# A two-layer graph block on eight cores: where the routing weight of a mixture of experts is multiplied in, and which engine adds the bias

## The chip, the cores and the metric

One Trainium2 chip. The same program runs on all 8 cores, each on one of the 8 batch elements, with no exchange between them. The metric is the device time in microseconds of the slowest core; lower is better.

## The reference, cut to what matters

x has 8 batch elements of 1024 rows of 128. A layer norm and a masked attention (4 heads of 32, softmax within chunks of 128 keys) come first, with an output projection, a residual and a second layer norm. The change touches the part behind it, on the layer-normed x:

```python
gate_logits = x_flat @ Wg + bg + bias
topk_vals, topk_idx = jax.lax.top_k(gate_logits, TOP_K)      # 2 of 8 experts
topk_w = jax.nn.softmax(topk_vals, axis=-1)
combine = (jax.nn.one_hot(topk_idx, NUM_EXPERTS, dtype=x.dtype) * topk_w[..., None]).sum(axis=1)
h = jax.nn.relu(jnp.einsum('td,edh->teh', x_flat, W1) + b1)  # hidden 256
y = jnp.einsum('teh,ehd->ted', h, W2) + b2
out = jnp.einsum('ted,te->td', y, combine)                   # and x + out
```

All 8 experts are computed for every row, and the combine weight (zero for six of them) multiplies each.

## The kernel before

Each core holds its 1024 rows as two chunks of 512 (NQ = 2, QC = 512). Each engine has its own instruction stream in an order written out by hand, and the streams are tied by semaphores.

**Attention.** 16 steps (2 chunks by 8 key blocks) run as a software pipeline over TensorE, VectorE (clip), ScalarE (exponentials) and GpSimd (sums of contexts). Chunk 0's normalisations and its router run inside it. Its last steps lie at about 90 to 107 us.

**Router of a chunk.** Residual, two layer norms (stats, centre, norm2, stats, norm3), a transpose of the normalised x, called x2 (turn_x2), the gates, 12 small VectorE steps (choose), a transpose of the 8 weights per row (turn_comb), copied by ScalarE (copy_comb). Chunk 1's router runs between the experts of chunk 0: its steps stand in VectorE's stream between the experts' passes, and its matmuls in TensorE's.

**Experts.** 16 of them (n = 0 to 15: 8 for chunk 0, 8 for chunk 1). Products of float32 precision are made from an upper part (the value rounded to fp32r, TensorE's fast form of float32) and a lower part (the rest): W_hi x_hi + W_lo x_hi + W_hi x_lo. For each expert:
- up(n), TensorE: 2 halves of the hidden size, 3 matmuls each, into PSUM bank pair scores (two pairs in turn). Its b1 is not in it.
- relu(n), ScalarE: relu with b1 as bias, to relu, 2 passes of 128x512.
- weighted(n, k), VectorE: relu times the expert's routing weight, 2 passes. The weight must stand in all 128 partitions. For experts 0 and 1 of a chunk spread_weight makes it by a matmul of 16 rows (combT against pick) in PSUM; for 2 to 7 SP writes the 8 weights to DRAM and reads each back 128-fold (spread).
- upper_hidden(n), ScalarE: weighted rounded to fp32r, hid_hi, 2 passes.
- lower_hidden, GpSimd or VectorE: weighted minus hid_hi, hid_lo. Both halves on GpSimd, or from expert 6 on (and for 3) the second on VectorE.
- down(n), TensorE: 6 matmuls, all of a chunk's 8 experts added up in one bank, pden. The bank starts with the transposed x and b2 weighted by combT (the base, L622 and L625). copy_y copies it in two halves to SBUF, and SP stores them.

TensorE's order in the steady part is up(n + 1), down(n - 2). up(n) waits until relu(n - 2) has read its banks, and down(n) for hid_hi and hid_lo. Three pairs of hid buffers are in use (HIDS = 3).

## Time and profile before

| | us |
|---|---|
| median of 3 runs | 172.99 (171.57 to 177.8) |
| the profiled execution, by the same clock | 172.17 |
| its span on the slowest core (core 4), first to last instruction | 170.3 |
| spans of the 8 cores | 164.6 to 170.3 |
| busy TensorE | 138.4 (81% of the span) |
| busy VectorE | 124.7 (73%) |
| busy ScalarE | 105.0 (62%) |
| busy GpSimd | 81.5 (48%) |
| mean granted TensorE clock, core 4 | 0.909 of full speed |

The profile is of one execution. Its times are microseconds from the first instruction of the core. An engine's busy time is the sum of its instructions, so overlapping matmul records count in full, and a matmul's start relative to the one before is a better measure of its cost than its length. PE is TensorE's matmuls, PEld its weight loads, DVE VectorE, ACT ScalarE, POOL GpSimd, SPq the queue from which SyncE issues DMAs.

### The profile page before, as it was taken

The page shows a single profiled execution, that of the slowest core. Times are in us where ns is not written, and L with a number is a line of the kernel's source. Part 1 is how long each engine was busy: PE and PEld are TensorE (multiplying, and loading weights), DVE is VectorE, ACT ScalarE, POOL GpSimd, SP SyncE. Part 2 cuts the span into 40 slices and gives each one's busy share as a digit, 9 for nine tenths or more (in the row PEclk, how much of TensorE's full clock was granted, in tenths as well). Part 3 has the DMA queues.
Part 4 walks back from the last instruction along what each step waited for, and adds up shares of the span by engine and source line. Part 5 has one row for each costly group of instructions (what it writes and reads, how often), then busy time and mean ns, then how long its engine had stood idle before and what let it go on. Part 6 is the DMA issues. An engine that isn't in the chain of part 4 may idle for free. (4 is left out here: it accounts for less than half of the span.)

```text
span 170.3 us, 2089 instructions; the slowest of 8 cores (164.6 to 170.3 us)
## 1 busy us (share of the span) xinstructions
PE 138.4 (81%) x646; PEld 75.2 (44%) x646; DVE 124.7 (73%) x212; ACT 105.0 (62%) x171; POOL 81.5 (48%) x83
## 2 busy tenths in 40 slices
PE   6439968499977999757956879799199999999992
PEld 6425625122222222312211226578078776778760
DVE  0257796399998885965455639599977985899991
ACT  3123635678859788337727695583664878768751
POOL 7101999000599435150199423266539535244670
PEclk9965999969999999996597899999855999999999
DMA  4699973969600000000000000039200008500001
GB/s 114 131 297 340 331 257 123 243 188 212 220 5 2 4 0 0 0 2 0 0 0 4 0 0 0 5 35 259 80 2 0 0 4 235 195 5 0 0 0 62
DMA packets 6554, 14.28 MB, mean 84 GB/s; under 512 B 752, under 2 KB 1408, under 8 KB 6416
## 3 DMA queue, kind: packets, MB, share of 16 engines
q1 hardware_dynamic: 6256, 13.68, 27.4%
q10 hardware_dynamic: 288, 0.48, 1.5%
q8 instruction: 5, 0.08, 0.3%
q14 instruction: 5, 0.04, 0.1%
HBM read 12.55 MB, written 1.61 MB: 83 GB/s over the span
## 5 line engine op out<-in xcount | busy, mean ns | idle before, releaser
L696 ACT ACTIVATE probs<-clipped 128x1024 f32<-128x1024 f32 x32 | 33.7, 1054 | 26.4 <-DVE clipped L877 26.3
L425 POOL TENSOR_TENSOR hid_lo<-weighted,hid_hi 128x512 fp32r<-128x512 f32 x21 | 29.4, 1413 | 25.3 <-ACT hid_hi L790 25.3
L877 DVE SCALAR_TENSOR_TENSOR clipped<-scores,adj 128x1024 f32<-128x1024 f32 x32 | 38.1, 1214 | 0.3 <-PE scores L480 0.3
L335 POOL TENSOR_TENSOR ctxs<-ctxs,part_ctx 128x512 f32<-128x512 f32 x14 | 17.9, 1278 | 29.4 <-DVE part_ctx L892 29.4
L480 PE MATMUL scores<-stack_q,stack_k 128*128 128x512 f32 x64 | 25.4, 481 | 7.6 <-DVE clipped L877 7.1
L480 PEld LDWEIGHTS scores<-stack_q,stack_k 128*128 128x128 f32 x64 | 10.4, 203 | 35.8 <-DVE clipped L877 20.6
L492 PE MATMUL pden<-probs,ones 128*32 128x512 f32 x128 | 18.8, 659 | 8.1 <-ACT lnden L703 5.2
L782 ACT ACTIVATE relu<-scores,consts 128x512 f32<-128x512 f32 x32 | 20.2, 684 | 7.2 <-PE scores L598 7.1
L504 PE MATMUL pctx<-probs,v 128*32 128x512 f32 x128 | 18.8, 662 | 0.0
L790 ACT ACTIVATE hid_hi<-weighted 128x512 fp32r<-128x512 f32 x32 | 18.4, 632 | 0.1
L892 DVE TENSOR_TENSOR part_ctx<-pctx,rden 128x512 f32<-128x512 f32 x14 | 9.6, 686 | 9.8 <-issue 7.4
L1070 DVE TENSOR_TENSOR weighted<-relu,spread 128x512 f32<-128x512 f32 x24 | 16.3, 727 | 0.2 <-ACT relu L782 0.2
L1078 DVE TENSOR_TENSOR hid_lo<-weighted,hid_hi 128x512 fp32r<-128x512 f32 x11 | 14.0, 1283 | 2.1 <-ACT hid_hi L790 2.0
L598 PE MATMUL scores<-x_hi,w_hi 128*128 128x512 f32 x32 | 13.5, 423 | 0.0
L598 PE MATMUL scores<-x_lo,w_hi 128*128 128x512 f32 x32 | 13.1, 410 | 0.0
L598 PE MATMUL scores<-x_hi,w_lo 128*128 128x512 f32 x32 | 13.1, 410 | 0.0
L631 PE MATMUL pden<-hid_hi,w_hi 128*128 128x512 f32 x32 | 11.5, 442 | 0.0
L634 PE MATMUL pden<-hid_lo,w_hi 128*128 128x512 f32 x32 | 11.1, 420 | 0.1
L340 POOL TENSOR_SCALAR w_hi<-w_raw 128x512 fp32r<-128x512 f32 x8 | 5.8, 730 | 10.2 <-DMA w_raw<-in_w 10.2
L342 POOL TENSOR_TENSOR w_lo<-w_raw,w_hi 128x512 fp32r<-128x512 f32 x8 | 10.3, 1284 | 0.7
L631 PE MATMUL pden<-hid_hi,w_lo 128*128 128x512 f32 x32 | 10.6, 413 | 0.0
L709 ACT ACTIVATE rden<-lnden 128x512 f32<-128x512 f32 x16 | 9.9, 618 | 0.0
(147 smaller groups left out, 199.8 us busy)
## 6 DMA issues: line engine op xcount, KB each, us to landing
adj<-in_adj SPq DMA_DIRECT2D x8, 512.0 KB, 13.8
spread<-comb_rows_dram SPq DMA_DIRECT2D x12, 256.0 KB, 4.9
w_raw<-in_w SPq DMA_DIRECT2D x1, 1024.0 KB, 13.7
stack_k<-qk_parts SPq DMA_DIRECT2D x4, 256.0 KB, 4.1
stack_q<-qk_parts SPq DMA_DIRECT2D x4, 256.0 KB, 5.5
w_raw<-in_w SPq DMA_DIRECT2D x4, 256.0 KB, 7.3
xall<-in_x SPq DMA_DIRECT2D x2, 256.0 KB, 6.1
out_dram<-lnden SPq DMA_DIRECT2D x4, 128.0 KB, 1.8
```

What stands on the lines that cost most here:

```text
L335: pool.tensor_tensor(ctxs[qc][:, :], ctxs[qc][:, :], part_ctx[g % 2][:, :], ALU.add).then_inc(s_add, 1)
L425: pool.tensor_tensor(hid[n % HIDS][1][:, k, :], act_m[n % HIDS][:, k, :], hid[n % HIDS][0][:, k, :].bitcast(F32), ALU.subtract).then_inc(( ...
L480: q = pe.matmul(sc[pair][:, i, :], stack[1][:, h, P * k:P * (k + 1)], stack[0][:, h, QC * qc:QC * (qc + 1)], start=True, stop=True)
L492: q = pe.matmul(pden[DH * h:DH * (h + 1), :], ones[:, :], probs[g % 3][:, h, :], start=True, stop=True)
L504: q = pe.matmul(pctx[g % 2][DH * h:DH * (h + 1), :], v[:, k, DH * h:DH * (h + 1)], probs[g % 3][:, h, :], start=True, stop=True)
L598: q = pe.matmul(sc[n % 2][:, k, :], w[:, e, cols], x[:, :], start=(at == 0), stop=(at == 2))
L631: pe.matmul(pden[:, :], w[:, e, P * k:P * (k + 1)], hi[:, k, :], start=False, stop=False)
L696: act.activation(probs[g % 3][:, heads, :], clipped[g % 2][:, heads, :], ACT.Exp, scale=CLIP / HALF)\
L782: act.activation(act_r[n % 2][:, k, :], sc[n % 2][:, k, :], ACT.Relu, bias=b1[:, e * HC + k:e * HC + k + 1]).then_inc(s_relu, 1)
L790: act.activation(hid[n % HIDS][0][:, k, :], act_m[n % HIDS][:, k, :], ACT.Copy).then_inc(s_hh, 1)
L877: dve.scalar_tensor_tensor(out=clipped[g % 2][:, heads, :], in0=sc[pair][:, :, :], scalar=-HALF, in1=bound[:, qc, k, :].unsqueeze(1).to_br ...
L1070: dve.tensor_tensor(act_m[n % HIDS][:, k, :], act_r[n % 2][:, k, :], weight, ALU.mult)\
```

## The change

- relu's output is no longer multiplied. ScalarE writes the upper part hid_hi straight from the bank (relu, rounded), and VectorE makes the lower part from the same bank in one instruction (max with 0, minus hid_hi). relu, weighted and GpSimd's lower parts are gone; so is the column-wise b1 for ScalarE.
- b1 is added by TensorE: each half of up starts with a matmul of 16 rows, b1_both (8 rows of upper, 8 of lower parts) against sel, of which one column is repeated 512 times. up's semaphore now counts halves.
- down(n) no longer adds up over experts. It fills one of the two pctx banks, VectorE multiplies it by the weight (weigh_y, to one of 4 buffers), and GpSimd adds it to acc (add_y). The very last is added by VectorE in halves.
- base(c) is a step of its own in pden, copied to acc by ScalarE (copy_base).
- All 8 weights of a chunk come by DMA; the spread matmuls and pick are gone. SP waits for weigh_y and no longer for weighted before it overwrites a weight.
- Orders: turn_comb(0) stands ahead of up(1), down(n) directly behind up(n + 1). On VectorE stats2(1) and all behind it stand one or two experts later, behind weigh_y. Stores: chunk 0 whole, chunk 1 in halves.
- Set-up: b1 is loaded behind b2 on SP, and GpSimd splits it (bias_parts) where it made pick.

```diff
+        b1_raw, b1_cut = (x2[0:2 * E, HC * i:HC * (i + 1), :].rearrange("p n d -> p (n d)") for i in range(2))
+        b1_hi = x2s[0:2 * E, 0:HID].bitcast(F32R)
...
-        act_r = [sb(f"relu{i}", [P, HC, QC]) for i in range(2)]
-        act_m = [sb(f"weighted{i}", [P, HC, QC]) for i in range(HIDS)]
+        yw += [sb(f"y_weighted{i}", [P, QC]) for i in range(YWS - 2, YWS)]
         comb_rows = sb("comb_rows", [COMB, QC])[DH:, :]
-        spread = sb("spread", [P, E - SPREAD_PE, QC])
+        spread = sb("spread", [P, E, QC])
...
+            sp.dma_start(b1_raw[:, :], t["b1"]).then_inc(s_b1, 16)
...
-                for e in range(SPREAD_PE, E):
+                for e in range(E):
                     if c == 1:
-                        sp.wait_ge(s_m, HC * (e + 1))
-                    sp.dma_start(spread[:, e - SPREAD_PE, :], t["comb"][e].partition_broadcast(P))\
-                        .then_inc(s_sp[e - SPREAD_PE], 16)
-
-            for c in range(NQ):
-                spread_weights(c)
-            for i in range(2 * NQ):
-
-                c, half = divmod(i, 2)
+                        sp.wait_ge(s_yw, e + 1)
+                    sp.dma_start(spread[:, e, :], t["comb"][e].partition_broadcast(P)).then_inc(s_sp[e], 16)
...
+            def bias_parts():
+
+                pool.wait_ge(s_b1, 16)
+                pool.tensor_scalar(b1_hi[:, :], b1_raw[:, :], 1.0, 0.0, ALU.mult, ALU.add).then_inc(s_b1p, 1)
+                pool.wait_ge(s_b1p, 1)
+                pool.wait_ge(s_low, 2)
+                pool.tensor_tensor(b1_cut[:, :], b1_hi[:, :].bitcast(F32), minus_low[:, :].to_broadcast([2 * E, HID]),
+                                   ALU.mult).then_inc(s_b1p, 1)
+                pool.wait_ge(s_b1p, 2)
+                pool.tensor_tensor(b1_both[:, :], b1_raw[:, :], b1_cut[:, :], ALU.add).then_inc(s_b1p, 1)
+                pool.wait_ge(s_ident, 1)
+                pool.tensor_tensor(sel[:, :], ident[0:2 * E, 0:E], ident[0:2 * E, E:2 * E], ALU.add).then_inc(s_sel, 1)
...
+            def add_y(n):
+
+                c = n // E
+                pool.wait_ge(s_acc_in, c + 1)
+                pool.wait_ge(s_yw, n + 1)
+                if n > 0:
+                    pool.wait_ge(s_acc, n)
+                pool.tensor_tensor(acc[c][:, :], acc[c][:, :], yw[n % YWS][:, :], ALU.add).then_inc(s_acc, 1)
+
+            for n in range(last_expert):
+                if n == 5:
                     lower_x2()
-                lower_hidden(n, 0)
-                if n not in LOWER_BY_DVE:
-                    lower_hidden(n, 1)
+                add_y(n)
...
-                if n >= 2:
-                    pe.wait_ge(s_relu, HC * (n - 1))
                 hi, lo = x2p[c]
                 w_hi, w_lo = w_parts[0]
                 for k in range(HC):
                     cols = slice(P * k, P * (k + 1))
-                    for w, x, at in ((w_hi, hi, 0), (w_lo, hi, 1), (w_hi, lo, 2)):
-                        q = pe.matmul(sc[n % 2][:, k, :], w[:, e, cols], x[:, :], start=(at == 0), stop=(at == 2))
-                q.then_inc(s_up, 1)
-
-            def spread_weight(c, e):
-
-                if e == 0:
-                    pe.wait_ge(s_cT, c + 1)
+                    if n >= 2:
+                        pe.wait_ge(s_hl, HC * (n - 2) + k + 1)
+                    bank = sc[n % 2][:, k, :]
+                    pe.matmul(bank, b1_both[:, cols], sel[:, e:e + 1].to_broadcast([2 * E, QC]), start=True, stop=False)
+                    for w, x in ((w_hi, hi), (w_lo, hi)):
+                        pe.matmul(bank, w[:, e, cols], x[:, :], start=False, stop=False)
+                    pe.matmul(bank, w_hi[:, e, cols], lo[:, :], start=False, stop=True).then_inc(s_up, 1)
+
+            def base(c):
+
+                pe.wait_ge(s_cT, c + 1)
                 if c == 0:
-                    if e == 0:
-                        pe.wait_ge(s_pick, 1)
-                    pe.wait_ge(s_pc, G - 1 + e)
+                    pe.wait_ge(s_res, 2)
                 else:
-                    pe.wait_ge(s_m, HC * (e + 1))
-                pe.matmul(pctx[e][:, :], pick[:, e, :], combT[c][:, :], start=True, stop=True).then_inc(s_cb, 1)
...
+                for i in range(TC):
+                    pe.matmul(pden[:, P * i:P * (i + 1)], xall[:, TC * c + i, :], ident[:, :], start=(i == 0), stop=False,
+                              is_transpose=True)
+                for last, part in enumerate(b2):
+                    q = pe.matmul(pden[:, :], part[:, :], combT[c][:, :], start=False, stop=(last == 1))
+                q.then_inc(s_base, 1)
...
             def down(n):
-                c, e = divmod(n, E)
-                if e == 0:
-                    if c == 0:
-                        pe.wait_ge(s_res, 2)
-                    else:
-                        pe.wait_ge(s_ye, 2 * c)
-
-                    for i in range(TC):
-                        pe.matmul(pden[:, P * i:P * (i + 1)], xall[:, TC * c + i, :], ident[:, :], start=(i == 0), stop=False,
-                                  is_transpose=True)
-                    for part in b2:
-                        pe.matmul(pden[:, :], part[:, :], combT[c][:, :], start=False, stop=False)
+                e = n % E
+                if n < 2:
+                    pe.wait_ge(s_pc, G - 1 + n)
+                else:
+                    pe.wait_ge(s_yw, n - 1)
                 hi, lo = hid[n % HIDS]
                 w_hi, w_lo = w_parts[1]
+                out = pctx[n % 2][:, :]
                 pe.wait_ge(s_hh, HC * (n + 1))
-                for w in (w_hi, w_lo):
+                for at, w in enumerate((w_hi, w_lo)):
                     for k in range(HC):
-                        pe.matmul(pden[:, :], w[:, e, P * k:P * (k + 1)], hi[:, k, :], start=False, stop=False)
+                        pe.matmul(out, w[:, e, P * k:P * (k + 1)], hi[:, k, :], start=(at == 0 and k == 0), stop=False)
                 for k in range(HC):
-                    wait_lower(pe, n, k)
-                    q = pe.matmul(pden[:, :], w_hi[:, e, P * k:P * (k + 1)], lo[:, k, :], start=False,
-                                  stop=(e == E - 1 and k == HC - 1))
+                    pe.wait_ge(s_hl, HC * n + k + 1)
+                    q = pe.matmul(out, w_hi[:, e, P * k:P * (k + 1)], lo[:, k, :], start=False, stop=(k == HC - 1))
                 q.then_inc(s_dn, 1)
 
             up(0)
+            turn_comb(0)
             up(1)
-            turn_comb(0)
             out_project(1)
-            for e in range(SPREAD_PE):
-                spread_weight(0, e)
-            up(2)
-            for n in range(NQ * E + 2):
+            for n in range(NQ * E):
                 if n == 1:
-                    up(3)
-                if 3 <= n < last_expert:
+                    base(0)
+                if n + 1 < NQ * E and n >= 1:
                     up(n + 1)
+                if n == 5:
+                    gates(1)
+                if n == 7:
+                    turn_comb(1)
+                down(n)
                 if n == 4:
                     turn_x2(1)
-                if E <= n < E + SPREAD_PE:
-                    spread_weight(1, n - E)
-                if n >= 2:
-                    down(n - 2)
-                if n == 4:
-                    gates(1)
-                if n == 6:
-                    turn_comb(1)
+                if n == 8:
+                    base(1)
...
-            def relu(n):
-                e = n % E
-                act.wait_ge(s_up, n + 1)
-                if n >= 2:
-                    act.wait_ge(s_m, HC * (n - 1))
+            def upper_hidden(n, k):
+                act.wait_ge(s_up, HC * n + k + 1)
+                if n >= HIDS and k == 0:
+                    act.wait_ge(s_dn, n - HIDS + 1)
+                act.activation(hid[n % HIDS][0][:, k, :], sc[n % 2][:, k, :], ACT.Relu).then_inc(s_hh, 1)
+
+            def copy_base(c):
+                act.wait_ge(s_base, c + 1)
+                act.activation(acc[c][:, :], pden[:, :], ACT.Copy).then_inc(s_acc_in, 1)
+
+            upper_hidden(0, 0)
+            upper_hidden(0, 1)
+            copy_comb(0)
+            for n in range(1, NQ * E):
+                if n == 2:
+                    copy_base(0)
+                if n == 9:
+                    copy_base(1)
                 for k in range(HC):
-                    act.activation(act_r[n % 2][:, k, :], sc[n % 2][:, k, :], ACT.Relu,
-                                   bias=b1[:, e * HC + k:e * HC + k + 1]).then_inc(s_relu, 1)
-
-            def upper_hidden(n):
-                if n >= HIDS:
-                    act.wait_ge(s_dn, n - HIDS + 1)
-                for k in range(HC):
-                    act.wait_ge(s_m, HC * n + k + 1)
-                    act.activation(hid[n % HIDS][0][:, k, :], act_m[n % HIDS][:, k, :], ACT.Copy).then_inc(s_hh, 1)
-
-            def copy_y(c):
-                act.wait_ge(s_dn, (c + 1) * E)
-                for half in range(2):
-                    cols = slice(QC // 2 * half, QC // 2 * (half + 1))
-                    act.activation(ysb[c][:, cols], pden[:, cols], ACT.Copy).then_inc(s_ye, 1)
-
-            relu(0)
-            copy_comb(0)
-            relu(1)
-            for n in range(1, NQ * E + 1):
-                if n == E + 2:
-                    copy_y(0)
-                if n == 4:
-                    copy_x2(1)
-                if n == E - 1:
-                    copy_comb(1)
-                upper_hidden(n - 1)
-                if n == 1:
+                    upper_hidden(n, k)
+                if n == 2:
                     rstd_of(mv2[:, :, :], rstd2[:, :], s_mv2, 2, s_eps2, s_r2)
-                if n < last_expert:
-                    relu(n + 1)
-                if n == 2:
+                if n == 3:
                     rstd_of(mv3[:, :, :], rstd3[:, :], s_mv3, 2, s_eps3, s_r3)
                 if n == 5:
+                    copy_x2(1)
+                if n == 6:
                     exp_difference(1)
-            copy_y(1)
+                if n == 7:
+                    copy_comb(1)
...
-            def weighted(n, k):
+            def lower_hidden(n, k):
+
+                dve.wait_ge(s_hh, HC * n + k + 1)
+                upper, lower = hid[n % HIDS]
+                dve.scalar_tensor_tensor(out=lower[:, k, :], in0=sc[n % 2][:, k, :], scalar=0.0,
+                                         in1=upper[:, k, :].bitcast(F32), op0=ALU.max, op1=ALU.subtract)\
+                    .then_inc(s_hl, 1)
+
+            def weigh_y(n, cols, last):
+
                 c, e = divmod(n, E)
-                if e < SPREAD_PE:
-                    weight = pctx[e][:, :]
+                dve.wait_ge(s_sp[e], 16 * (c + 1))
+                dve.wait_ge(s_dn, n + 1)
+                if n >= YWS:
+                    dve.wait_ge(s_acc, n - YWS + 1)
+                q = dve.tensor_tensor(yw[n % YWS][:, cols], pctx[n % 2][:, cols], spread[:, e, cols], ALU.mult)
+                if last:
+                    q.then_inc(s_yw, 1)
                 else:
-                    weight = spread[:, e - SPREAD_PE, :]
-                if k == 0:
-                    if e < SPREAD_PE:
-                        dve.wait_ge(s_cb, SPREAD_PE * c + e + 1)
-                    else:
-                        dve.wait_ge(s_sp[e - SPREAD_PE], 16 * (c + 1))
-                    if n >= HIDS:
-
-                        dve.wait_ge(s_hh, HC * (n - HIDS + 1))
-                        for half in range(HC):
-                            wait_lower(dve, n - HIDS, half)
-                dve.wait_ge(s_relu, HC * n + k + 1)
-                dve.tensor_tensor(act_m[n % HIDS][:, k, :], act_r[n % 2][:, k, :], weight, ALU.mult)\
-                    .then_inc(s_m, 1)
-
-            def lower_hidden(n):
-
-                dve.wait_ge(s_hh, HC * (n + 1))
-                if n >= HIDS:
-                    dve.wait_ge(s_dn, n - HIDS + 1)
-                dve.tensor_tensor(hid[n % HIDS][1][:, 1, :], act_m[n % HIDS][:, 1, :], hid[n % HIDS][0][:, 1, :].bitcast(F32),
-                                  ALU.subtract).then_inc(s_hl1d, 1)
-
-            residual(1)
+                    q.then_inc(s_yh, 1)
+
             for n in range(NQ * E + 1):
                 if n <= last_expert:
                     for k in range(HC):
-                        weighted(n, k)
-                if n - 1 in LOWER_BY_DVE:
-                    lower_hidden(n - 1)
+                        lower_hidden(n, k)
+                if 1 <= n <= last_expert:
+                    weigh_y(n - 1, slice(0, QC), True)
                 if n == 0:
+                    residual(1)
+                if n == 1:
                     stats2(1)
-                if n == 1:
+                if n == 2:
                     centre(1)
                     norm2(1)
+                if n == 3:
                     stats3(1)
-                if n == 2:
+                if n == 4:
                     norm3(1)
-                if n == 4:
+                if n == 6:
                     for step in range(BEFORE_EXP):
                         choose(1, step)
-                if n == 5:
+                if n == 7:
                     for step in range(BEFORE_EXP, TOP_STEPS):
                         choose(1, step)
+            for half in range(2):
+                cols = slice(QC // 2 * half, QC // 2 * (half + 1))
+                weigh_y(last_expert, cols, half == 1)
+                dve.wait_ge(s_acc, last_expert + half)
+                dve.wait_ge((s_yh, s_yw)[half], (1, NQ * E)[half])
+                dve.tensor_tensor(acc[1][:, cols], acc[1][:, cols], yw[last_expert % YWS][:, cols], ALU.add)\
+                    .then_inc(s_acc, 1)
```

## Rows read from the trace of the kernel before

**Rows 1.** Windows, core 4: span, engines' busy us (instructions), granted clock, DMA share, GB/s.
```profile
120.00:137.00 17.00, 12.98 (x47) 10.54 (x47) 14.72 (x26) 10.49 (x20) 10.67 (x8) 0.70 0.03 10
...
147.00:167.00 20.00, 19.94 (x84) 14.82 (x82) 18.82 (x20) 14.03 (x26) 10.84 (x7) 1.00 0.05 15
```

**Rows 2.** TensorE in order of time (start, length), up of two successive experts, late.
```profile
153.57 0.39 PE L598 MATMUL scores<-x_hi,w_hi 128*128 128x512 f32 x1
...
156.37 0.39 PE L598 MATMUL scores<-x_hi,w_hi 128*128 128x512 f32 x1
```

**Rows 3.** Timeline of TensorE and its weight loads around one spread matmul (L611).
```profile
139.85 0.39 PE L598 MATMUL scores<-x_hi,w_hi 128*128 128x512 f32 x1
...
141.01 0.40 PE L598 MATMUL scores<-x_lo,w_hi 128*128 128x512 f32 x1
141.34 0.18 PEld L611 LDWEIGHTS pctx<-combT,pick 16*128 16x128 f32 x1 [0.37 <-issue]
141.34 0.49 PE L611 MATMUL pctx<-combT,pick 16*128 16x512 f32 x1
...
143.26 0.40 PE L598 MATMUL scores<-x_hi,w_hi 128*128 128x512 f32 x1
```

**Rows 4.** Timeline of TensorE at the base of chunk 1 (16-row weights at L625).
```profile
148.07 0.60 PE L622 MATMUL pden<-ident,xall 128*128 128x128 f32 x4
148.60 0.49 PE L625 MATMUL pden<-combT,b_hi 16*128 16x512 f32 x1
148.94 0.39 PE L625 MATMUL pden<-combT,b_lo 16*128 16x512 f32 x1
149.26 0.74 PE L631 MATMUL pden<-hid_hi,w_hi 128*128 128x512 f32 x2
```

**Rows 5.** Timeline of TensorE: start of the expert stage, and its stall.
```profile
103.52 0.50 PE L598 MATMUL scores<-x_hi,w_hi 128*128 128x512 f32 x1
...
107.86 0.62 PE L536 MATMUL misc<-ident,comb 128*40 128x128 f32 x4 [1.28 <-DVE comb L989]
108.32 1.06 PE L516 MATMUL pden<-consts,ctxs 128*128 128x128 f32 x8
...
119.52 0.39 PE L598 MATMUL scores<-x_lo,w_hi 128*128 128x512 f32 x1
123.73 1.12 PE L523 MATMUL misc<-ident,x 128*128 128x128 f32 x4 [3.82 <-DVE x L935]
...
127.20 1.71 PE L530 MATMUL misc<-consts,x2s 128*128 128x8 f32 x8
...
131.04 0.63 PE L598 MATMUL scores<-x_lo,w_hi 128*128 128x512 f32 x1
131.47 1.05 PE L631 MATMUL pden<-hid_hi,w_hi 128*128 128x512 f32 x2
```

**Rows 6.** VectorE instructions by tile and line: ns min/median/max (one: thrice the same).
```profile
L892 DVE TENSOR_TENSOR part_ctx<-pctx,rden x14: 658/691/693, 41.8 to 105.3; 128x512 f32<-128x512 f32 x14
...
L845 DVE SCALAR_TENSOR_TENSOR q_lo<-pctx,consts,q_hi x1: 751/751/751, 15.2 to 15.2; 128x512 fp32r<-128x512 f32 x1
...
L1078 DVE TENSOR_TENSOR hid_lo<-weighted,hid_hi x11: 678/1459/1786, 127.0 to 164.8; 128x512 fp32r<-128x512 f32 x11
```

**Rows 7.** VectorE: busy us in a window, and two instructions in order of time.
```profile
109.41:136.60 27.19, 24.77 (x55) 0.81 0.25 60
...
115.10 3.10 DVE L926 SCALAR_TENSOR_TENSOR xall<-res,rstd,xall 128x128 f32<-128x128 f32 x4
...
120.62 3.05 DVE L935 TENSOR_SCALAR x<-xall,mv,rstd 128x128 f32<-128x128 f32 x4
```

**Rows 8.** SP's DMA issues in time; and from issue to landing, spread loads.
```profile
112.26 3.79 SPq L288 DMA_DIRECT2D spread<-comb_rows_dram  x6
...
DMA to landing us min/median/max: 3.3/4.9/6.8
```

**Rows 9.** Timeline of ScalarE, the last two instructions.
```profile
167.20 0.66 ACT L796 ACTIVATE lnden<-pden 128x256 f32<-128x256 f32 x2 [3.09 <-PE pden L634]
```

73 lines of the change are left out of this document (32 added, 41 removed).

## The prediction

> **What bounds the kernel now.** I read the busy time by stretch first, then TensorE's instructions in order of time in the expert stage, then the chain's last members, and VectorE's own stretch. The expert stage is what the change touches. It starts with the first up matmul at 103.52 [rows 5] and its last matmul ends as the closing copy starts, at 167.20 [rows 9]: 63.7 us. The reader is to see two halves. From 147 to 167 TensorE is busy 19.94 of 20.00 us at clock 1.00 while VectorE is busy 18.82, ScalarE 14.03 and GpSimd 10.84 [rows 1]: TensorE sets the pace. There one expert takes 156.37 - 153.57 = 2.80 us [rows 2], 12 matmuls of 0.233 us each, 1.40 for up and 1.40 for down. From 120 to 137 TensorE is busy only 12.98 of 17.00 us at a mean clock of 0.70 [rows 1]. It idles from about 119.9 to 123.73 until chunk 1's normalised x (x2) is there, and then matmuls stand 131.47 - 131.04 = 0.43 us apart, the lower of the two clocks (1.2 GHz) [rows 5]. That half is set by the in-order chain of chunk 1's router on VectorE, from its residual at 109.41 to the last step before the comb turn at 136.6: a window of 27.2 us, of which VectorE is busy 24.77 [rows 7].
>
> The stage's sum at the full clock: 16 x 2.80 = 44.8; the four spread matmuls about 2.1 (below); the rest 5.7, namely two bases of 1.3 (149.26 - 148.07 = 1.19 [rows 4] and 0.1 behind), the two comb turns 0.35 each, the output projection 1.0, the x2 turn about 0.5, the gates about 0.9 (1.71 as recorded at the low clock, halved) [rows 4, 5]. That is 52.6, so 11.1 us of the 63.7 are stalls and the low clock.
>
> **The change, part by part.**
>
> *TensorE, the b1 matmul.* up now begins each of its two halves with a matmul of 16 rows, b1_both against a column of sel repeated 512 times: 2 per expert, 32 in all. The nearest row is the matmul that spreads a routing weight, also 16x128 weights against 16x512, between two of 128 rows (L611). The last scores matmul before it starts at 141.01; its own weight load and matmul start at 141.34, not at 141.24, so the load isn't hidden, and the record is 0.49 long where others have 0.39 [rows 3]. The same gap comes again behind it. What it costs altogether is read from the period: with one such matmul the expert takes 143.26 - 139.85 = 3.41 [rows 3] against 2.80 [rows 2], so 0.61 to 0.62 us where a matmul of 128 rows takes 0.233. Each b1 matmul is entered from 128 rows and left to 128 rows, as that one. Expert: 12 x 0.233 + 2 x 0.62 = 4.04 us, of which up 2.64, down 1.40. Bounds: 0.233 each (3.27 per expert) if the exposed loads come from the wait in front of L611 and not from its shape; 0.62 is the top. Against the lower bound speaks the base, where two 16-row matmuls with no wait between them stand 0.34 apart [rows 4]. That the moving operand is one repeated column has no row; I take it at no extra. I take 0.62.
>
> By rows, a matmul of 16 rows costs more than one of 128. The Trainium skill, TensorE: Matmul & The Clock Gate, "Step-by-step: what each phase is for" and "LDWEIGHTS", has time follow the columns alone, and the next load run under the matmul in flight; by that 32 b1 matmuls are 7.5 us and by the rows 19.8. This case's rows disagree so far (0.62 against 0.233), and the rule's case is rival B.
>
> *TensorE, removed and moved.* The four spread matmuls go (-2.1). Base goes in front of down(1) and behind down(8), same matmuls, its sum then copied to SBUF by ScalarE; down goes to two pctx banks. Down follows up one expert later, not two; under it lies up(n+1), 2.64 us, against one ScalarE and one VectorE pass for each half, so the wait is hidden so long as VectorE isn't late. turn_comb(0) moves ahead of up(1): the comb is there at 107.86 [rows 5] and up(0) ends at 103.52 + 2.64 = 106.2, so TensorE idles 1.7, and then up(1) stands ahead of the output projection, which moves from 108.3 to 110.9, and chunk 1's residual from 109.4 to 112.05.
>
> *VectorE.* Before: 2 weighted passes and from expert 6 on 1 lower part. After: 2 lower parts and 1 weighing of y, each with one operand in PSUM. Nearest rows: 0.69 for part_ctx and 0.75 for a lower part of q or k [rows 6]; I take 0.65 back to back, as the pipelined records overlap a little. So 3 x 0.65 = 1.95 per expert, under 4.04. The lower parts with two SBUF operands took 0.68 to 1.79, median 1.46 [rows 6]; the longer ones lie beside GpSimd passes. Chunk 1's router: its busy 24.77 [rows 7] held, by the order of the stream, 12 weighted passes (at 0.65, 7.8) and 1 lower part (about 1), so 16.0 of router. Two of its steps, norm2 at 3.10 and norm3 at 3.05 [rows 7], lay beside GpSimd passes, which now are one per expert; I take 3 us off. New stretch: router 13.0, lower parts of experts 1 to 7 14 x 0.65 = 9.1, weighings 0 to 6 4.6, together 26.7. Waits: weigh_y(0) stands in front of stats2 and needs weight 0, now a row that comes by DMA. The spread loads are issued from 112.26 and land 3.3 us later at best [rows 8], so 115.6, and VectorE, done with lower(1) at 114.0, waits 1.6. I put 4.8 more (an estimate from walking both streams with these prices) for waits on ups, downs and on ScalarE (rstd3 and exp_difference stand in front of its next upper parts). 33.1 us in all: comb of chunk 1 at 145.2.
>
> *TensorE up to there* has 9 ups (23.8), 7 downs (9.8), a base (1.3) and 3.1 of the others, 38.0, and the first idle 1.7, so it reaches turn_comb(1) at 103.5 + 38.0 + 1.7 = 143.2 and waits 2.0. The stall of 3.8 at 119.9 and the low clock behind it go, as ups and downs now fill that time.
>
> *ScalarE and GpSimd.* ScalarE has 2 passes per expert in place of 4, GpSimd one add in place of one or two lower parts. Neither is on the path [rows 1]; nothing for them. *Set-up.* bias_parts replaces pick_rows and one 16 KB load is queued on SP ahead of the stack loads; both are long done at 103.5. Bound: 0 to 0.3 us. *Second broadcast.* It needs copy_comb(1) (147.0) and two DMA steps (2.5 and 3.3), so 152.8; down(8) is done at 151.0 and down(10), first to need its result, comes at about 159. Hidden.
>
> *End.* Before: one ScalarE copy in halves behind the last matmul, 167.20 to the end at 170.3, 3.1 us [rows 9]. After: two weighings and two adds of 256 columns in turn, about 0.4 each with their semaphores, the DMA behind the last: 3.9. +0.8.
>
> **Sum.** 16 x 4.04 = 64.6, the rest 5.7, idle 1.7 + 2.1 (with the turn's own gap) = 3.8: 74.1 against 63.7, +10.4; end +0.8; +11.2 on a span of 170.3 is 181.5. The profiled execution took 172.17 by the clock of the times, so 1.9 above its span: 183.4. The median shown, 172.99, is 0.8 above it: 184.2.
>
> **Rivals.** *A, the forecast*: 184.2; own range 180 to 189. It falls if the exposed loads aren't there.
>
> *B, a b1 matmul costs 0.233.* Up is 1.87. The router chain on VectorE barely moves, since it rests on VectorE's own work: comb 1 at about 144.3. Behind it 0.4 + one down 1.4 + 7 ups 13.1 + 8 downs 11.2 + base 1.3, to 171.7, and 3.9: span 175.6, 178.3 by the median. The Trainium skill's column rule above would bring this. For it: the two L611 matmuls had waits in front. Against: the base.
>
> *C, not slower: VectorE's relief from GpSimd carries the router.* With lower parts and norms no longer stretched, VectorE's 33.1 falls by 8, half of it waits, and comb 1 is there at 137. For it: 1.79 against 0.68 in one and the same instruction [rows 6]. The same relief decides nothing while ups cost 2.64, as TensorE's own 38.0 us of work reach 143; it decides only with ups at 1.87, then from 144.3 - 5.3 = 139.0 on for no change, and gives 168.3, so 171. The Trainium skill, GPSIMD Engine Reference, "Specifications", has the two engines share SBUF interfaces where a VectorE instruction has two SBUF inputs; rows 6 agree.
>
> *D, a longer stall.* If weight 0 lands 6.8 after issue and not 3.3 [rows 8], stats2 and all behind it slip 3.5, TensorE runs out of ups (up(4) needs lower(2)), idles as at 119.9, and the lower clock returns, which cost (the 7.7 us from 123.73 to 131.47 [rows 5] at about half rate, so some 3.5) as much again: +7, 191.
>
> **How the numbers follow.** A 0.60, B 0.17, D 0.15, C 0.08. Range 176.5 to 191: it leaves out C, half of D and the low end of B. 2% of 173 is 3.5 us, about what can be told from no change. Faster by that: half of C, 0.04. Within: the rest of C and a third of B, 0.10. Slower: 0.86.
>
> **What would show it.** In the steady stretch an expert 4.0 us apart (B: 3.3), each b1 matmul with a weight load that starts 0.1 late; VectorE's lower parts under 0.75 with no long ones; TensorE idle about 1.7 ahead of turn_comb(0) and about 2 ahead of turn_comb(1), clock 1.00 between; the end 3.9 us behind the last matmul. A stall over 3 us with a low clock behind it would be D; a comb turn of chunk 1 ahead of 140, C.

## The result, and the profile after

The changed kernel takes 185.04 us (median of 4 runs, 183.77 to 187.67) against 173.07 for the kernel before: a ratio of 1.0698, 95% interval 1.0575 to 1.0821. It is slower by 12 us. Some executions are slower than the rest, with the cores of one die at a lower granted clock: the ratios leave them out, and the times from here on are medians without them (184.46 us against 172.99 for this pair). The profiled execution took 185.62; its span on the slowest core is 183.9 us, 1.7 below it (the spans of the 8 cores are 180.5 to 183.9).

| | before | after |
|---|---|---|
| span of the slowest core, us | 170.3 | 183.9 |
| busy TensorE, us | 138.4 | 155.3 |
| busy VectorE, us | 124.7 | 116.7 |
| busy ScalarE, us | 105.0 | 86.6 |
| busy GpSimd, us | 81.5 | 72.0 |

VectorE, ScalarE and GpSimd together do 36 us less, and TensorE 17 us more. The first fence is the busy time by stretch, core 4, columns as in [rows 1].

```profile
105.00:115.00 10.00, 9.93 (x28) 6.82 (x29) 3.10 (x6) 2.37 (x4) 0.00 (x0) 0.50 0.40 118
115.00:145.00 30.00, 29.05 (x110) 18.01 (x109) 23.55 (x56) 9.54 (x20) 10.51 (x8) 1.00 0.14 32
145.00:149.00 4.00, 3.21 (x10) 2.29 (x10) 0.95 (x5) 2.13 (x4) 0.00 (x0) 0.61 0.03 6
149.00:179.50 30.50, 30.47 (x111) 19.12 (x110) 15.62 (x24) 8.78 (x16) 9.42 (x8) 1.00 0.35 78
```

From 149 us to the last matmul TensorE is busy 30.47 of 30.50 us and no other engine for much more than half of it (VectorE 15.62). TensorE sets the pace, as in the second row of [rows 1], and now no other engine is near it. The next is the timeline of TensorE and its weight loads for one expert there (start, length):

```profile
162.12 0.18 PEld L595 LDWEIGHTS scores<-sel,b_both 16*128 16x128 f32 x1 [0.35 <-issue]
162.12 0.48 PE L595 MATMUL scores<-sel,b_both 16*128 16x512 f32 x1
...
162.52 0.19 PEld L597 LDWEIGHTS scores<-x_hi,w_hi 128*128 128x128 f32 x1 [0.23 <-issue]
162.53 0.50 PE L597 MATMUL scores<-x_hi,w_hi 128*128 128x512 f32 x1
...
164.62 0.62 PE L626 MATMUL pctx<-hid_hi,w_hi 128*128 128x512 f32 x2
...
166.10 0.48 PE L595 MATMUL scores<-sel,b_both 16*128 16x512 f32 x1
```

An expert takes 166.10 - 162.12 = 3.98 us against 2.80 [rows 2]. Up is 2.50 (162.12 to 164.62) in place of 1.40; down is 1.48 up to the next start. The difference lies at the b1 matmuls: L595's weight load starts with its matmul and not under the one before, as at L611 [rows 3], and so does the first load of L597 behind it. One b1 matmul costs (3.98 - 2.80) / 2 = 0.59 us, where a matmul of 128 rows costs 0.233.

The marks of the stage, TensorE in order of time, to hold against [rows 5]:

```profile
100.75 0.48 PE L595 MATMUL scores<-sel,b_both 16*128 16x512 f32 x1
...
105.07 1.04 PE L531 MATMUL misc<-ident,comb 128*40 128x128 f32 x4 [1.65 <-DVE comb L967]
...
132.11 0.66 PE L518 MATMUL misc<-ident,x 128*128 128x128 f32 x4 [0.16 <-DVE x L913]
...
145.79 1.00 PE L531 MATMUL misc<-ident,comb 128*40 128x128 f32 x4 [1.57 <-DVE comb L967]
...
178.85 0.61 PE L629 MATMUL pctx<-hid_lo,w_hi 128*128 128x512 f32 x2
```

The stage begins at 100.75 and its last matmul ends at 179.5: 78.7 us, against 63.7. The stall of 3.8 us ahead of the x2 turn is down to none (132.11). TensorE idles 1.65 us ahead of the comb turn of chunk 0 and 1.57 ahead of that of chunk 1. The granted clock of the first window is 0.50, the lower of its two levels (1.2 GHz); it fell behind the first idle and covers 105 to 115 us. It falls again for 3 us behind the second. On 7 of the 8 cores it falls in the first place, on the six beside core 4 for a shorter time (a mean of 0.66 in the same window); on core 3 it does so only later.

VectorE's lower part by its line (ns min/median/max), and three steps in order of time:

```profile
L1035 DVE SCALAR_TENSOR_TENSOR hid_lo<-scores,hid_hi x32: 674/690/692, 104.9 to 177.4; 128x512 fp32r<-128x512 f32 x32
```

```profile
115.09 0.69 DVE L1046 TENSOR_TENSOR y_weighted<-pctx,spread 128x512 f32<-128x512 f32 x1 [0.74 <-PE pctx L629]
...
122.93 1.14 DVE L904 SCALAR_TENSOR_TENSOR xall<-res,rstd,xall 128x128 f32<-128x128 f32 x4
...
129.95 2.11 DVE L913 TENSOR_SCALAR x<-xall,mv,rstd 128x128 f32<-128x128 f32 x4
```

All 32 lower parts took 0.67 to 0.69 us, also beside GpSimd; before, with both operands in SBUF, 0.68 to 1.79 [rows 6]. norm2 (122.93) takes 1.14 in place of 3.10 and norm3 (129.95) 2.11 in place of 3.05 [rows 7].

### The profile page after: what moved, and what is told of

Read it like the earlier page. It is cut to its first block, busy times and chain, and to the rows that moved or that the text cites. A ratio compares the mean times of both kernels' runs of the same rounds, so it can differ in the third digit from the quotient of the medians.

```text
span 183.9 us, 2106 instructions; the slowest of 8 cores (180.5 to 183.9 us)
## 1 busy us (share of the span) xinstructions
PE 155.3 (84%) x674; PEld 78.8 (43%) x674; DVE 116.7 (63%) x220; ACT 86.6 (47%) x137; POOL 72.0 (39%) x82
## 4 chain that ended last, share of the span: by engine, by line
PE 35%; DVE 7%; issue 5%; ACT 2%; POOLq 1%; DVEq 0%; ACTq 0%
PE scores L597 10%; PE pctx L626 8%; PE scores L595 6%; PE pctx L629 4%; PE scores L598 3%; DVE clipped L855 1%; PE misc L531 1%; DVE y_weighted L1046 1%; PE pden L511 1%; DVE x L946 1%; ACT x L705 1%; PE misc L518 1%; PE pden L611 1%; POOLq L70 1%; DVE chosen L953 1%
## 5 line engine op out<-in xcount | busy, mean ns | idle before, releaser
L423 POOL TENSOR_TENSOR lnden<-lnden,y_weighted 128x512 f32<-128x512 f32 x15 | 19.5, 1299 | 55.0 <-DVE y_weighted L1046 40.1
L1035 DVE SCALAR_TENSOR_TENSOR hid_lo<-scores,hid_hi 128x512 fp32r<-128x512 f32 x32 | 21.2, 686 | 21.7 <-ACT hid_hi L770 21.7
L770 ACT ACTIVATE hid_hi<-scores 128x512 fp32r<-128x512 f32 x32 | 18.5, 596 | 23.5 <-PE scores L598 23.4
L597 PE MATMUL scores<-x_hi,w_hi 128*128 128x512 f32 x32 | 16.5, 517 | 0.0
L595 PE MATMUL scores<-sel,b_both 16*128 16x512 f32 x32 | 15.7, 491 | 0.0
L1046 DVE TENSOR_TENSOR y_weighted<-pctx,spread 128x512 f32<-128x512 f32 (+1 forms) x17 | 11.1, 655 | 3.1 <-PE pctx L629 2.4
L597 PE MATMUL scores<-x_hi,w_lo 128*128 128x512 f32 x32 | 13.1, 408 | 0.0
L626 PE MATMUL pctx<-hid_hi,w_hi 128*128 128x512 f32 x32 | 11.2, 434 | 0.0
L595 PEld LDWEIGHTS scores<-sel,b_both 16*128 16x128 f32 x32 | 6.0, 188 | 11.8 <-issue 10.5
L626 PE MATMUL pctx<-hid_hi,w_lo 128*128 128x512 f32 x32 | 10.8, 422 | 0.0
L629 PE MATMUL pctx<-hid_lo,w_hi 128*128 128x512 f32 x32 | 10.7, 419 | 0.0
```

Of the source, the lines that this page charges most:

```text
L423: pool.tensor_tensor(acc[c][:, :], acc[c][:, :], yw[n % YWS][:, :], ALU.add).then_inc(s_acc, 1)
L595: pe.matmul(bank, b1_both[:, cols], sel[:, e:e + 1].to_broadcast([2 * E, QC]), start=True, stop=False)
L597: pe.matmul(bank, w[:, e, cols], x[:, :], start=False, stop=False)
L626: pe.matmul(out, w[:, e, P * k:P * (k + 1)], hi[:, k, :], start=(at == 0 and k == 0), stop=False)
L629: q = pe.matmul(out, w_hi[:, e, P * k:P * (k + 1)], lo[:, k, :], start=False, stop=(k == HC - 1))
L770: act.activation(hid[n % HIDS][0][:, k, :], sc[n % 2][:, k, :], ACT.Relu).then_inc(s_hh, 1)
```

## The experiments

Each ratio is to the kernel before, run beside the experiment on the same chip. That kernel took 171.5 to 173.0 us by chip, so where experiments of different chips are compared, the ratios say more than the times. Diffs are to the changed kernel unless said otherwise; "..." marks what is left out.

### What the b1 matmul costs, and why

**no_b1.** The b1 matmul is left out.

```diff
-                    pe.matmul(bank, b1_both[:, cols], sel[:, e:e + 1].to_broadcast([2 * E, QC]), start=True, stop=False)
...
```

> The changed kernel without its 32 b1 matmuls (the bias is left out of the hidden layer; nothing else changes). Theory A, the 16-row matmuls carry the loss: an expert 2.80 us apart in the steady stretch where the changed kernel has 3.98, TensorE's work 32 x 0.59 = 19 us less. Not all of it comes off the time, since chunk 1's router on VectorE then sets its half: 170 to 175 us against 185. Theory B, the loss lies in the new order and in VectorE's in-order chain: 181 us or more.

176.48 us, ratio 1.028 (1.021 to 1.035). So 7 to 8 of the 12 us go with it. The time lies above the range of theory A, 170 to 175, and well below the 181 of theory B: the b1 matmuls carry most of the loss, and 4 to 5 us are still to be found. TensorE, two experts in the steady stretch:

```profile
160.30 0.39 PE L596 MATMUL scores<-x_hi,w_hi 128*128 128x512 f32 x1
...
163.02 0.39 PE L596 MATMUL scores<-x_hi,w_hi 128*128 128x512 f32 x1
```

The expert takes 2.72 us. Held against this kernel, the nearest one, a b1 matmul costs (3.98 - 2.72) / 2 = 0.63 us.

**b1_128rows.** The same sum in 128 rows.

```diff
-        b1_both = sb("b1_both", [2 * E, HID], F32R)
+        b1_both = sb("b1_both", [P, HID], F32R)
...
-        sel = sb("sel", [2 * E, E], F32R)
+        sel = sb("sel", [P, E], F32R)
...
-                    pe.matmul(bank, b1_both[:, cols], sel[:, e:e + 1].to_broadcast([2 * E, QC]), start=True, stop=False)
+                    pe.matmul(bank, b1_both[:, cols], sel[:, e:e + 1].to_broadcast([P, QC]), start=True, stop=False)
...
```

In the set-up, which is left out here, GpSimd zeroes both tiles and then writes rows 0 to 15.

> The same b1 matmuls with weights and moving operand of 128 rows, rows 16 to 127 zero: eight times the rows for the same result. Theory A, what costs is the change of height between two matmuls, which leaves the weight load uncovered: 0.233 us each in place of 0.59, an expert 3.27 us apart, 175 to 179 us. Rival A2, what costs is the moving operand that repeats one column 512 times: still 3.98 and 185 us. Rival B, order and VectorE: 183 us or more.

178.9 us (179.5 as the median of all 4), ratio 1.042 (1.031 to 1.054), in the range expected. That is about 5 us faster with a matmul of eight times the rows. TensorE and its loads in order of time:

```profile
158.18 0.19 PEld L599 LDWEIGHTS scores<-sel,b_both 128*128 128x128 f32 x1
158.41 0.38 PE L599 MATMUL scores<-sel,b_both 128*128 128x512 f32 x1
...
158.62 0.39 PE L601 MATMUL scores<-x_hi,w_hi 128*128 128x512 f32 x1
...
161.56 0.38 PE L599 MATMUL scores<-sel,b_both 128*128 128x512 f32 x1
```

Here the load of L599 starts at 158.18, under the matmul before; the next matmul follows 0.21 us later; and from the second half of one expert to that of the next it is 161.56 - 158.41 = 3.15 us. One b1 matmul costs (3.15 - 2.72) / 2 = 0.22 us. The height, the number of rows of the weights, is the cause, and the repeated column costs nothing, as this matmul has it too. The time doesn't fall by all of 16 x 0.83 = 13 us: in its trace TensorE idles 3.18 us ahead of the comb turn of chunk 1, waiting for VectorE, in place of 1.57.

**moving_tile.** 16 rows again, with 512 different columns, so that something other than b1 is added.

```diff
-                    pe.matmul(bank, b1_both[:, cols], sel[:, e:e + 1].to_broadcast([2 * E, QC]), start=True, stop=False)
+                    pe.matmul(bank, b1_both[:, cols], hi[0:2 * E, :], start=True, stop=False)
```

> The 16-row b1 matmuls with the first 16 rows of x2's upper part as moving operand, 512 different columns, so that what is added to the hidden layer is not b1. Theory A: nothing changes, an expert 3.98 us apart, about 185 us. Rival A2 (the repeated column costs): 3.27 us apart and 175 to 179 us.

184.90 us, one execution. TensorE in order of time:

```profile
161.37 0.50 PE L595 MATMUL scores<-x_hi,b_both 16*128 16x512 f32 x1
...
162.68 0.49 PE L595 MATMUL scores<-x_hi,b_both 16*128 16x512 f32 x1
```

From the start of one half to the next it is 1.31 us, and 1.30 in the changed kernel with its repeated column. So rival A2 is out from both sides.

**b1_together.** Both b1 matmuls of an expert first, then its six others.

> Both b1 matmuls of an expert stand next to each other at the start of up, so that the height changes twice per expert and not four times. Theory A: the second of the pair costs about 0.34, as the second 16-row matmul of the base did, the pair 0.93 in place of 1.18: an expert 3.73 us apart and, where TensorE sets the pace, 3 to 4 us less, 181 to 182 us. If each 16-row matmul has a fixed price of 0.59 whatever stands around it: 3.98 and 185 us.

182.46 us, ratio 1.065 (1.057 to 1.072) against 1.070 (1.058 to 1.082): 1 to 2 us off at best, less than the 3 to 4 expected and not clear of the noise. The trace is clearer:

```profile
160.07 0.70 PE L593 MATMUL scores<-sel,b_both 16*128 16x512 f32 x2
...
160.70 0.50 PE L599 MATMUL scores<-x_hi,w_hi 128*128 128x512 f32 x1
...
163.66 0.70 PE L593 MATMUL scores<-sel,b_both 16*128 16x512 f32 x2
```

The expert takes 3.59 us (163.66 - 160.07), the pair 0.63 up to the next start. Both are less than expected, 3.73 and 0.93. The expert without b1 takes 2.72, so a pair costs 0.87 here and two apart 1.26. With 0.22 for each matmul this leaves 0.43 for two changes of height and 0.82 for four: the price is one for each change of height, about 0.2 us, and the second 16-row matmul of a pair doesn't pay it. Why so little of the 0.39 us per expert comes off the time isn't settled; on the profiled core the granted clock was 0.50 from 135 to 140 us.

**before_plus16.** The kernel before, with a 16-row matmul of ready tiles at the start of each half of up, which adds a wrong value to the hidden layer.

```diff
+                    pe.matmul(sc[n % 2][:, k, :], b2[0][:, :], pick[:, 0:QC // P, :].rearrange("k e p -> k (e p)"),
+                              start=True, stop=False)
...
```

> The kernel before with one more matmul of 16 rows at the start of each half of up (weights and moving operand are tiles that lie ready, so that something other than 0 is added to the hidden layer); nothing else of the change is in it. Theory A: an expert 2.80 + 2 x 0.59 = 3.98 us apart, 19 us more of TensorE's work, some of it in the place of the stall and the low clock of 120 to 137 us: 182 to 188 us against 172. If the price belongs to the changed kernel's other order or banks: 3.27 us apart and 176 to 180 us.

181.9 us, ratio 1.055 (1.048 to 1.061), at the low end of what was expected. A window, columns as in [rows 1], and TensorE in order of time:

```profile
120.00:137.00 17.00, 15.73 (x66) 10.01 (x64) 15.77 (x26) 10.59 (x20) 10.88 (x8) 1.00 0.01 3
...
155.19 0.49 PE L598 MATMUL scores<-pick,b_hi 16*128 16x512 f32 x1
...
159.22 0.49 PE L598 MATMUL scores<-pick,b_hi 16*128 16x512 f32 x1
```

The expert goes from 2.80 [rows 2] to 4.03 us: (4.03 - 2.80) / 2 = 0.62 each. The price doesn't belong to the changed kernel: 5.5 of the 7.0% of loss come in the kernel before with nothing else of the change in it. The 32 matmuls are about 20 us of TensorE's work there and cost 9 us of time. The window tells where the rest went: in these 17 us TensorE was busy 12.98 at a clock of 0.70 [rows 1] and is now busy 15.73 at 1.00, so the new work fills the stall, and the low clock behind it is gone. The two rows are of different cores (4 and 0), but seven of the eight cores kept 1.00 from 105 to 145 us here, and none did before.

### What is left without b1: the order

VectorE's timeline in no_b1, around the first weighing of y:

```profile
109.58 1.28 DVE L1034 SCALAR_TENSOR_TENSOR hid_lo<-scores,hid_hi 128x512 fp32r<-128x512 f32 x2
114.53 0.69 DVE L1045 TENSOR_TENSOR y_weighted<-pctx,spread 128x512 f32<-128x512 f32 x1 [3.67 <-DMA spread<-comb_rows_dram]
```

The first weighing waits 3.67 us for weight 0 from DRAM, and stats2 and the rest of chunk 1's router stand behind it. In the changed kernel it waited only 0.74, and for down(0) (115.09 above), as TensorE was later still. The comb turns of chunk 0 and chunk 1 in no_b1, then that of chunk 1 in the kernel before:

```profile
106.03 0.62 PE L531 MATMUL misc<-ident,comb 128*40 128x128 f32 x4 [2.66 <-DVE comb L966]
...
143.39 1.04 PE L531 MATMUL misc<-ident,comb 128*40 128x128 f32 x4 [4.07 <-DVE comb L966]
```

```profile
136.59 0.62 PE L536 MATMUL misc<-ident,comb 128*40 128x128 f32 x4 [0.29 <-DVE comb L989]
```

In no_b1 they lie 37.4 us apart, with TensorE idle 4.07 ahead of the second; before, 28.7 (107.86 [rows 5] to 136.59).

**no_b1_router.** no_b1 with the router of chunk 1 one expert earlier on all engines, and ahead of the weighing on VectorE:

```diff
+                if n == 0:
+                    residual(1)
+                    stats2(1)
+                if n == 1:
+                    centre(1)
+                    norm2(1)
...
                 if 1 <= n <= last_expert:
                     weigh_y(n - 1, slice(0, QC), True)
-                if n == 0:
-                    residual(1)
-                if n == 1:
-                    stats2(1)
-                if n == 2:
-                    centre(1)
-                    norm2(1)
...
```

> The kernel without b1 (bias left out of the hidden layer), and chunk 1's router one expert earlier on all engines and ahead of the weighing of y on VectorE. Theory D, what is left of the loss without b1 (176.5 against 172) is the later router, which stands behind the first weighing and its weight from DRAM: the comb turn of chunk 1 comes 3 us or more sooner than 37 us behind that of chunk 0, and 171 to 174 us. Rival: it doesn't move, since VectorE then meets the same wait one step later: 175 us or more.

171.6 us, ratio 0.998 (0.994 to 1.003), as expected: the rest of the loss is gone, about 5 us. TensorE's comb turns, and two experts:

```profile
104.82 1.04 PE L531 MATMUL misc<-ident,comb 128*40 128x128 f32 x4 [2.67 <-DVE comb L966]
...
133.69 1.04 PE L531 MATMUL misc<-ident,comb 128*40 128x128 f32 x4 [4.06 <-DVE comb L966]
...
148.28 0.43 PE L596 MATMUL scores<-x_hi,w_hi 128*128 128x512 f32 x1
...
151.43 0.43 PE L596 MATMUL scores<-x_hi,w_hi 128*128 128x512 f32 x1
```

The turns lie 28.9 us apart. So the order was the rest. Two things changed in it, the expert behind which each step stands and its place ahead of the weighing, and no run parts them. It isn't a gain on the kernel before either, though TensorE has the same 12 matmuls per expert and all other engines less. Part of that lies in the clock: in the profiled execution its expert takes 3.15 us on this core (151.43 - 148.28), as the granted clock from 145 to 165 us is 0.81 here and on five others, where core 6, at 1.00, takes 2.72 and ends at 167.2 us against 170.0. Its rows:

```profile
145.00:165.00 20.00, 20.00 (x76) 16.39 (x76) 14.05 (x21) 8.44 (x15) 7.73 (x6) 0.81 0.20 70
```

**b1_128rows_router.** Both mends: 128 rows, and the router one expert earlier. The result is complete.

> The whole change with b1 matmuls of 128 rows and the router one expert earlier; the result is complete. By theory D 3 to 5 us under the 179.5 of the one with 128 rows alone, as two bounds are taken off: 174 to 177 us, and still not faster than the kernel before, as an expert costs TensorE 3.2 us in place of 2.8. Rival (D wrong): 179 us or more.

174.4 us, ratio 1.013 (1.007 to 1.020), in the range expected and 5 us under b1_128rows. Its comb turns:

```profile
108.22 0.61 PE L535 MATMUL misc<-ident,comb 128*40 128x128 f32 x4 [2.23 <-DVE comb L971]
...
136.60 0.69 PE L535 MATMUL misc<-ident,comb 128*40 128x128 f32 x4 [3.19 <-DVE comb L971]
```

28.4 us apart. This is the fastest complete form of the change that was run, and it doesn't beat the kernel before.

**router_early.** The order mended, the 16 rows kept.

> The changed kernel, b1 matmuls of 16 rows, with chunk 1's router one expert earlier on all engines and ahead of the weighing of y; the result is complete. It closes the square of height (16 or 128 rows) by order (as changed or earlier). If TensorE's own work sets the comb turn of chunk 1 here (it idles only 1.57 us ahead of it), the order can give at most about 2 us: 183 to 185 us. If order and height add up as 179.5 to 174.4 suggests: 179 to 181 us.

184.6 us, one execution, against 184.5 for the changed kernel: in the range expected where TensorE's own work sets the turn, and no gain can be seen. One execution gives no interval. Its comb turns:

```profile
105.83 0.62 PE L531 MATMUL misc<-ident,comb 128*40 128x128 f32 x4 [1.64 <-DVE comb L967]
...
140.77 0.62 PE L531 MATMUL misc<-ident,comb 128*40 128x128 f32 x4 [1.55 <-DVE comb L967]
```

They lie 34.9 us apart and no longer 40.7, and still nothing is seen to come off the time. My reading is that, while TensorE sets the pace, a router that is ready sooner only moves which of its matmuls come first. Height and order don't add up: the order is worth about 5 us once an up is short, and nothing that could be seen before.

**bias_scalar.** b1 on ScalarE, which makes two passes per half; no b1 matmul.

```diff
-                act.activation(hid[n % HIDS][0][:, k, :], sc[n % 2][:, k, :], ACT.Relu).then_inc(s_hh, 1)
...
+                act.activation(hid[n % HIDS][0][:, k, :], sc[n % 2][:, k, :], ACT.Relu, bias=bias)
...
+                act.activation(act_r[n % 2][:, k, :], sc[n % 2][:, k, :], ACT.Relu, bias=bias).then_inc(s_hh, 1)
...
-                dve.scalar_tensor_tensor(out=lower[:, k, :], in0=sc[n % 2][:, k, :], scalar=0.0,
-                                         in1=upper[:, k, :].bitcast(F32), op0=ALU.max, op1=ALU.subtract)\
+                dve.tensor_tensor(lower[:, k, :], act_r[n % 2][:, k, :], upper[:, k, :].bitcast(F32), ALU.subtract)\
...
```

> The changed kernel with b1 back on ScalarE: per half one pass that writes the upper part with b1 as bias and one that writes the float32 relu to SBUF; VectorE subtracts the two there; no b1 matmul. The result is complete. Theory A: an expert 2.8 us apart, as without b1, ScalarE 2.4 us of that; VectorE's lower parts have two SBUF operands again and stretch beside GpSimd's one add per expert (up to 1.3 to 1.8 us for one of the two). 175 to 179 us, no more than 2 us above the kernel without b1 (176.5). If ScalarE's two extra passes or the stretched lower parts set the pace: 3.3 us or more apart and 181 us or more.

183.22 us, ratio 1.063 (1.058 to 1.068). I had expected 175 to 179: a miss. TensorE, then ScalarE, in order of time:

```profile
126.62 0.70 PE L606 MATMUL pctx<-hid_hi,w_hi 128*128 128x512 f32 x2 [2.87 <-ACT relu L754]
...
145.62 1.04 PE L514 MATMUL misc<-ident,comb 128*40 128x128 f32 x4 [5.17 <-DVE comb L951]
...
160.11 0.63 PE L606 MATMUL pctx<-hid_hi,w_hi 128*128 128x512 f32 x2
...
162.91 0.63 PE L606 MATMUL pctx<-hid_hi,w_hi 128*128 128x512 f32 x2
```

```profile
123.63 0.30 ACT L639 ACTIVATE mv<-mv,eps 128x4 f32<-128x4 f32 x1 [6.34 <-DVE mv L870]
```

The steady expert is 2.80 us, as foreseen; the loss is in the first half, where TensorE idles up to 2.87 (126.62) and 5.17 us (145.62). At 123.63 ScalarE had stood 6.34 us in front of rstd3, for VectorE's statistics, with the next expert's passes queued behind it; these passes now take 2.3 us per expert and come late for down. How the 6 to 7 us above no_b1 divide over these waits isn't known. **bias_scalar_router**, with both orders mended:

> As the one with b1 on ScalarE, and the order mended at both places: up(1) ahead of the comb turn of chunk 0, and chunk 1's router one expert earlier on all engines and ahead of the weighing of y on VectorE, so that it doesn't stand behind the wait for the first weight (3.7 us in the kernel without b1). Theory D, this wait and the order are what is left of the loss without b1 (176.5 against 172): 167 to 173 us, not slower than the kernel before. Rival: what is left comes from VectorE's third pass and the longer end: 175 us or more.

178.4 us, ratio 1.034 (1.030 to 1.038): 5 us better for the order, still outside the 167 to 173 expected. The same waits stand in its trace: 6.40 us of ScalarE in front of rstd3, 2.27 us of TensorE for relu, 5.93 ahead of the comb turn of chunk 1.

### The low clock

**filler.** 7 matmuls of no use in place of the 1.65 us idle ahead of the comb turn of chunk 0.

> The changed kernel with 7 matmuls of no use behind up(0), where TensorE idles 1.65 us ahead of the comb turn of chunk 0; all else in its place. If the idle alone lets the clock fall: no stretch at 0.50 from 105 to 115 us and none instead, 180 to 182 us. If the fall is only put off, as with up(1) in that place (190.4 us): a stretch at 0.50 later, and 185 us or more.

187.9 us, ratio 1.092 (1.083 to 1.102): 3 to 4 us slower than the changed kernel, where I had hoped for 180 to 182. The windows of core 4, its turn of x2, and the spans of two cores:

```profile
105.00:115.00 10.00, 9.93 (x46) 6.57 (x45) 4.37 (x9) 3.91 (x7) 0.83 (x1) 1.00 0.29 41
...
135.00:145.00 10.00, 10.00 (x27) 6.76 (x26) 4.57 (x9) 1.91 (x4) 1.55 (x1) 0.50 0.00 0
```

```profile
130.51 0.66 PE L518 MATMUL misc<-ident,x 128*128 128x128 f32 x4 [1.71 <-DVE x L915]
```

```profile
core 0: 177.1 us, clock 0.961
...
core 4: 186.1 us, clock 0.908
```

The clock stays at 1.00 from 105 to 115, and falls at 132 us, for longer (to 145). Cores 0, 3, 5 and 7 kept 1.00 in all five windows to 155 us and end at 177 to 179; the slowest core sets the time. But the filler took away one idle only: with the full clock TensorE is at the turn of x2 before x2 is there, and idles 1.71 us (0.16 in the changed kernel), just before its clock falls. The three cores whose clock fell there (1, 2 and 4) had idled 1.56 to 1.71 us, the others none or up to 1.19. So this run doesn't show that an idle of this length is harmless. Nor does such an idle suffice: core 4 of b1_128rows idles 1.71 us at the same turn (130.36), and its clock stays at 1.00 to 140 us. **comb_after_up1**, the comb turn of chunk 0 behind up(1) again:

> The changed kernel with one step moved back: up(1) ahead of the comb turn of chunk 0, as in the kernel before. Theory C: TensorE's idle 1.65 us there is what lets the granted clock fall for the 10 us behind it (105 to 115 us at 0.50, on 7 of 8 cores); with up(1) in that place the idle is gone, the stretch runs at the full clock and chunk 1's residual comes 4 to 5 us sooner: 179 to 182 us against 185. Rival: the clock falls for what came before the idle (the sparse end of attention): still a stretch at 0.50, 183 us or more.

188.9 us (190.4 as the median of all 5), ratio 1.097 (1.090 to 1.104): slower too, where 179 to 182 was expected. No reading of the clock is taken from its profile. What decides when the clock falls stays open.

## Why the prediction was right, point by point

184.2 us was forecast (range 176.5 to 191) and 185.04 came; the total agrees better than its terms, and that is luck. By the spans it is 183.9 against 181.5: the stage took 4.6 us more than forecast and the end 0.5, and the stage began 2.8 sooner. Of the remaining 2.4 another 1.4 went as the median shown lies 0.6 us under the profiled execution, where the forecast had put it 0.8 above.

- **The b1 matmul, 0.62 each, expert 4.04**: right, 0.59 and 3.98. The weight load starts about 0.1 late, as said (162.12, where the matmul before started at 161.80). The price was shown in both kernels, and the cause, the change of height, by rows 128 against 16. That the repeated column costs nothing was assumed and holds. That time follows the columns and not the rows, as the Trainium skill has it (TensorE: Matmul & The Clock Gate, "Step-by-step: what each phase is for" and "LDWEIGHTS"), the traces bear out for the load by itself (0.18 us for 16 rows, 0.19 for 128) and for matmuls of equal height (0.22 to 0.23). Where the height changes they say 0.6.
- **The idle of 1.7 and 2.1 us ahead of the comb turns**: 1.65 and 1.57.
- **"clock 1.00 between"**: wrong. The step that failed is the one that let the low clock go together with the stall of 3.8 us. The stall went, but the low clock, which in the kernel before began within it at about 122 us, came some 17 us sooner, 105 to 115 us at 0.50, and once more for 3 us. The stage took 78.7 in place of 74.1 us. The two low stretches, about 10 and 3.4 us at half rate, are 6.7 us by that count; the other terms were together about 2 too high, 1.0 of it the b1 price.
- **The stage's start at 103.5**: off by 2.8 us. The kernel before began it between 98.1 and 103.5 on its cores and core 4 was the last; the changed one at 100.75 on core 4. I had taken one core's start for the kernel's. This is the miss that cancels part of the others.
- **VectorE's work**: right in size, lower parts 0.69 with none stretched, and the 3 us taken off for norm2 and norm3 were 2.9. The wait for weight 0, put at 1.6, was 0 for the weight, since the low clock made TensorE later; without b1 it is 3.67. Rival D's first half, a late weight in front of the router, thus turned up where TensorE was out of the way; with the order mended about 5 us came off.
- **Rival B** priced b1 at 0.233 and gave 178.3: the kernel that makes this true took 178.9. **Rival C** (the router carried by a freed VectorE) fell with it: the comb turns lay 37.4 us apart even without b1.
- **The end**: 183.9 - 179.5 = 4.4 us, not 3.9.

Where the 12 us go, by the ratios: in the order as changed, 16 in place of 128 rows is about 5 (1.070 to 1.042), b1 at all 2.5 (to 1.028), the order 5 (to 0.998, the kernel before); each is uncertain by 1 to 2 us. With the order mended first, the rows alone are about 10 (184.6 to 174.4, the first from one execution). So the height of the b1 matmul is the largest cause and covers the order: as long as it is there, mending the order gives nothing that could be seen. What part of each step is the low clock's isn't parted; it moves from run to run and from core to core.

## What to carry to other kernels

A matmul of few rows isn't cheap: between matmuls of 128 rows one of 16 cost 0.6 us, and one padded with zeros to 128 rows 0.2. Where short ones can't be padded, put them side by side, as only the changes of height cost. Work taken off engines with slack bought nothing while TensorE set the pace, and mending the order showed only once that bound was off: settle what sets the pace before the rest is tuned.

## What the runs showed of the hardware that was not expected

- Filling a 1.65 us idle of TensorE kept the clock at 1.00 behind it, but on core 4 it fell 27 us later, behind an idle of 1.71 us that had not been there (0.50 from 132 to 145), and the kernel was 3 us slower. In b1_128rows the same idle brought no fall.
- In no_b1_router the granted clock stood at 0.81 on cores 0 to 5 from 145 us on, matmuls 0.26 us apart, and at 1.00 on core 6 with matmuls 0.23 us apart. No run here tells what brings it.
- Lower parts with one operand in PSUM were all 0.67 to 0.69 us beside a busy GpSimd; with both in SBUF up to 1.79. bias_scalar, in which they have both in SBUF again beside one GpSimd add per expert, has a mean of 0.885 and a longest of 1.78 us, against 0.686 in the changed kernel:

```profile
L1019 DVE TENSOR_TENSOR hid_lo<-relu,hid_hi 128x512 fp32r<-128x512 f32 x32 | 27.7, 885 | 15.7 <-ACT relu L754 15.4
```

The Trainium skill, GPSIMD Engine Reference, "Specifications", names two SBUF inputs as one of the cases in which the two engines contend; the rows agree.
